# A decoder layer with masked attention: half of the causal masks written by ScalarE instead of TensorE, the rotation sum on GpSimd, and the moves of the split queries and keys issued part by part

### Which function is being tuned?

```python
# attention: 16 query heads, 4 key/value heads, head width 16, rotary positions
q = rope(x @ Wq + bq); k = rope(x @ Wk + bk); v = x @ Wv + bv
scores = einsum('bhtd,bhTd->bhtT', q, k) / sqrt(16) + where(causal, 0, -1e9)
attn = einsum('bhtT,bhTd->bhtd', softmax(scores), v) @ Wo + bo
x = layernorm(x + attn)
# one of four experts for each token, chosen by its token number (w[e] is 256 x 256)
x = layernorm(x + (silu(x @ w[e].T) * (x @ w[e].T)) @ w[e])
# last block: a shared feed-forward plus a scaled linear expert
shared = relu(x @ W_up.T) @ W_down.T
x = layernorm(x + shared + sum(softmax(top2(x @ W_gate.T))) * (x @ W_expert))
```

### What was edited?

- For batches 2 and 3 (step numbers from FILL_FROM = 24 on) the product of identity and mask is gone. ScalarE copies the mask (bf16) into the whole PSUM bank in a new step "mask", once VectorE has reduced the bank's previous content, and TensorE's max step waits for that copy (semaphore max_fill) and adds its products with start=False. The masks tensor grows by a block of zeros for this.
- The sum of the two rotated terms (qk_rot) moves from VectorE to GpSimd as a step "rot", with the same waits, for all four batches.
- The moves of batches 2 and 3, which were issued as one step after the low part was done, become three steps, one for each part, as those of batches 0 and 1 already were. Each of the three waits for the earlier user of the stacked tile.
- The lists of all five queues are ordered anew. Among other things the projections and rotations of batch 2 now stand ahead of the first max step of batch 0, and the moves of batch 2 stand before and after move_max of batch 1.

The diff; of the new lists only excerpts are shown:

```diff
@@ -66,6 +66,7 @@
 GROUPS = ((0, 1), (2,))
+FILL_FROM = 24
 RING = 22
...
     "sync": (
...
+        ("load_x", 0, 0), ("fetch", 2, 0), ("move_high", 0, 1), ("move_mid", 0, 1), ("move_mid", 0, 2),
+        ("move", 0, 1), ("move", 0, 2), ("move_high", 0, 2), ("move_high", 1, 0), ("move", 1, 0),
+        ("move_mid", 1, 0), ("zero", 0, 0), ("move_max", 0, 0), ("load_o", 0, 0), ("fetch_ex", 0, 0),
+        ("fetch_ex", 0, 1), ("fetch_ex", 0, 2), ("fetch_ex", 0, 3), ("fetch", 3, 0), ("fetch_ex", 0, 4),
+        ("fetch_ex", 0, 5), ("fetch_ex", 0, 6), ("move", 2, 0), ("move_max", 1, 0), ("move_high", 2, 0),
+        ("move_mid", 2, 0), ("fetch_ex", 0, 7), ("fetch_ex", 0, 8), ("fetch_ex", 0, 9), ("fetch_ex", 0, 10),
...
     "tensor": (
...
+        ("project", 0, 0), ("rank", 0, 0), ("project", 0, 1), ("project", 0, 2), ("project", 0, 3),
+        ("project", 1, 0), ("project", 1, 1), ("project", 1, 2), ("project", 1, 3), ("project", 2, 0),
+        ("project", 2, 1), ("project", 2, 2), ("max", 0, 0), ("max", 0, 1), ("slots", 0, 0), ("max", 0, 2),
+        ("max", 0, 3), ("max", 0, 4), ("max", 0, 5), ("max", 0, 6), ("max", 0, 7), ("max", 0, 8), ("max", 0, 9),
...
     "scalar": (
...
+        ("exp", 0, 10), ("exp", 0, 11), ("negate", 1, 0), ("kmove_mid", 2, 0), ("mask", 2, 0), ("mask", 2, 1),
+        ("heads_t", 0, 0), ("heads_t", 0, 1), ("exp", 1, 0), ("exp", 1, 1), ("exp", 1, 2), ("attn_t", 0, 0),
+        ("exp", 1, 3), ("exp", 1, 4), ("attn_t", 0, 1), ("exp", 1, 5), ("exp", 1, 6), ("exp", 1, 7), ("exp", 1, 8),
+        ("exp", 1, 9), ("mask", 2, 2), ("mask", 2, 3), ("exp", 1, 10), ("exp", 1, 11), ("mask", 2, 4),
+        ("high", 3, 0), ("mask", 2, 5), ("kmove_high", 3, 0), ("mask", 2, 6), ("mask", 2, 7), ("heads_t", 1, 0),
+        ("heads_t", 1, 1), ("mid", 3, 0), ("mask", 2, 8), ("mask", 2, 9), ("high", 3, 1), ("high", 3, 2),
+        ("attn_t", 1, 0), ("kmove", 3, 0), ("attn_t", 1, 1), ("mid", 3, 1), ("mid", 3, 2), ("mask", 2, 10),
+        ("mask", 2, 11), ("xg", 0, 0), ("xg", 0, 1), ("kmove_mid", 3, 0), ("mask", 3, 0), ("silu", 0, 0),
+        ("silu", 0, 1), ("negate", 2, 0), ("mask", 3, 1), ("hid_t", 0, 0), ("hid_t", 0, 1), ("mask", 3, 2),
+        ("mask", 3, 3), ("exp", 2, 0), ("exp", 2, 1), ("mask", 3, 4), ("y_ex", 0, 0), ("y_ex", 0, 1),
+        ("mask", 3, 5), ("xg", 1, 0), ("mask", 3, 6), ("xg", 1, 1), ("exp", 2, 2), ("exp", 2, 3), ("mask", 3, 7),
+        ("mask", 3, 8), ("silu", 1, 0), ("mask", 3, 9), ("exp", 2, 4), ("exp", 2, 5), ("mask", 3, 10),
...
     "vector": (
...
+        ("plan", 0, 0), ("rope", 0, 0), ("plan", 0, 1), ("rope", 0, 1), ("rope", 0, 2), ("rest", 0, 0),
+        ("rest", 0, 1), ("value", 0, 0), ("rope", 1, 0), ("rest", 0, 2), ("rope", 1, 1), ("rope", 1, 2),
+        ("value", 1, 0), ("rest", 1, 0), ("rest", 1, 1), ("rope", 2, 0), ("rope", 2, 1), ("rope", 2, 2),
+        ("rest", 1, 2), ("reduce", 0, 0), ("reduce", 0, 1), ("reduce", 0, 2), ("reduce", 0, 3), ("reduce", 0, 4),
+        ("reduce", 0, 5), ("reduce", 0, 6), ("reduce", 0, 7), ("reduce", 0, 8), ("reduce", 0, 9),
...
     "gpsimd": (
...
+        ("clear", 0, 0), ("rot", 0, 0), ("rot", 0, 1), ("rot", 0, 2), ("low", 0, 0), ("rot", 1, 0), ("rot", 1, 1),
+        ("low", 0, 1), ("low", 0, 2), ("rot", 1, 2), ("rot", 2, 0), ("x_bo", 0, 0), ("low", 1, 0), ("low", 1, 1),
+        ("low", 1, 2), ("rot", 2, 1), ("rot", 2, 2), ("x_bo", 1, 0), ("x_bo", 2, 0), ("low", 2, 0), ("low", 2, 1),
+        ("x_bo", 3, 0), ("low", 2, 2), ("causal", 0, 0), ("causal", 0, 2), ("causal", 0, 3), ("causal", 0, 5),
+        ("causal", 0, 6), ("causal", 0, 8), ("causal", 0, 9), ("causal", 0, 11), ("causal", 1, 0),
+        ("causal", 1, 2), ("causal", 1, 3), ("causal", 1, 5), ("causal", 1, 6), ("power1", 0, 0), ("causal", 1, 8),
...
@@ -245,10 +254,10 @@
 
 
         ident = sb("ident", [P, P])
-        masks = sb("masks", [P, 4 * P], BF16)
+        masks = sb("masks", [P, 5 * P], BF16)
         ident_bf = masks[:, 0:P]
-        causal = masks[:, P:2 * P]
-        before, ones = masks[:, 2 * P:3 * P], masks[:, 3 * P:]
+        causal, open_causal = masks[:, 2 * P:3 * P], masks[:, P:3 * P]
+        before, ones = masks[:, 3 * P:4 * P], masks[:, 4 * P:]
         tabs = sb("tabs", [P, 3 * S + 1 + NQB])
...
@@ -440,16 +449,13 @@
                     sp.wait_ge(s["v_mm"], b - 1)
                     sp.wait_ge(s["proj_mm"], 3 * (b - 1))
                     load(xt[:, :, c, :], xt_view[:, :, b, :], ld_xt[b])
-                elif name in ("move_high", "move_mid"):
-
-                    sp.wait_ge(s["hi_part" if name == "move_high" else "mid_part"], 3 * b + (i or NQB) + 1)
-                    parts_move(sp, b, i or 1, (0,) if name == "move_high" else (1,))
-                elif name == "move":
-                    sp.wait_ge(s["parts_done"], 3 * b + (i or NQB) + 1)
-
+                elif name in ("move_high", "move_mid", "move"):
+
+                    part = ("move_high", "move_mid", "move").index(name)
+                    sp.wait_ge(s[("hi_part", "mid_part", "parts_done")[part]], 3 * b + (i or NQB) + 1)
                     if b >= 2:
                         sp.wait_ge(s["score_mm"], UNITS * G * (b - 1) - (UNITS * G // 2 if i == 1 else 0))
-                    parts_move(sp, b, i or 1, (2,) if b < 2 else (0, 1, 2))
+                    parts_move(sp, b, i or 1, (part,))
                 elif name == "fetch_ex":
                     sp.wait_ge(s["plan_done"], PLANNED)
                     last_use = NTILE * b + i - RING
@@ -538,18 +544,22 @@
                     if i == UNITS * G // 2:
                         wait_moved(pe, b, 2)
                     n = UNITS * G * b + i
-                    if n >= 2:
+                    if n >= FILL_FROM:
+                        pe.wait_ge(s["max_fill"], n - FILL_FROM + 1)
+                    elif n >= 2:
                         pe.wait_ge(s["max_red"], n - 1)
                     ps = max_ps[n % 2]
                     if u == 0:
                         out = ps[:, :].rearrange("p (h k) -> p h k", h=R)
-                        pe.matmul(out, ident_bf[:, :], causal.unsqueeze(1).to_broadcast([P, R, P]), start=True, stop=False,
-                                  skip_group_check=True)
+                        if n < FILL_FROM:
+                            pe.matmul(out, ident_bf[:, :], causal.unsqueeze(1).to_broadcast([P, R, P]), start=True,
+                                      stop=False, skip_group_check=True)
                         hs, q0, nk = range(R), 0, P
                     else:
                         out = ps[:, :].rearrange("p (h k) -> p h k", h=2)
-                        pe.matmul(out[:, :, P:S], ident_bf[:, :], causal.unsqueeze(1).to_broadcast([P, 2, P]),
-                                  start=True, stop=False, skip_group_check=True)
+                        if n < FILL_FROM:
+                            pe.matmul(out[:, :, P:S], ident_bf[:, :], causal.unsqueeze(1).to_broadcast([P, 2, P]),
+                                      start=True, stop=False, skip_group_check=True)
                         hs, q0, nk = range(2 * (u - 1), 2 * u), P, S
                     for m, h in enumerate(hs):
                         last = pe.matmul(out[:, m, :], q_st[0:KQ, c, R * (g % 2) + h, g // 2, q0:q0 + P],
...
@@ -737,15 +749,13 @@
                             act.wait_ge(s["zeroed"], 16 * BY_DMA)
                     act.activation(probs[:, i, :], sc_ps[n % 2][:, :], ACT.Exp, scale=SCALE)\
                        .then_inc(s["exp_done"], 1)
-                elif name in ("kmove_high", "kmove_mid"):
-
-                    act.wait_ge(s["hi_part" if name == "kmove_high" else "mid_part"], 3 * b + 1)
-                    parts_move(act, b, 0, (0,) if name == "kmove_high" else (1,))
-                elif name == "kmove":
-                    act.wait_ge(s["parts_done"], 3 * b + 1)
+                elif name in ("kmove_high", "kmove_mid", "kmove"):
+
+                    part = ("kmove_high", "kmove_mid", "kmove").index(name)
+                    act.wait_ge(s[("hi_part", "mid_part", "parts_done")[part]], 3 * b + 1)
                     if b >= 3:
                         act.wait_ge(s["score_mm"], UNITS * G * (b - 2))
-                    parts_move(act, b, 0, (2,) if b < 2 else (0, 1, 2))
+                    parts_move(act, b, 0, (part,))
...
+                elif name == "mask":
+
+                    n = UNITS * G * b + i
+                    act.wait_ge(s["max_red"], n - 1)
+                    ps = max_ps[n % 2]
+                    if i % UNITS == 0:
+                        act.activation(ps[:, :].rearrange("p (h k) -> p h k", h=R),
+                                       causal.unsqueeze(1).to_broadcast([P, R, P]), ACT.Copy).then_inc(s["max_fill"], 1)
+                    else:
+                        act.activation(ps[:, :].rearrange("p (h k) -> p h k", h=2),
+                                       open_causal.unsqueeze(1).to_broadcast([P, 2, S]), ACT.Copy)\
```

(25 more changed lines are left out.)

### What does the profiler show before the change?

One profiled execution on the slowest core, in us unless ns is written; L12 is line 12 of the kernel. 1 busy time (PEld: TensorE's weight loads), 2 busy tenths in 40 slices (PEclk: granted clock), 3 DMA queues, 4 the chain that ended last, 5 costly groups with the idle time before them and its releaser, 6 DMA issues.

```text
span 170.9 us, 3354 instructions
## 1 busy us (share of the span) xinstructions
PE 143.6 (84%) x1026; PEld 90.1 (53%) x1026; DVE 116.9 (68%) x302; ACT 70.5 (41%) x162; POOL 70.8 (41%) x119
## 2 busy tenths in 40 slices
PE   6829968488798779977799999899997999999960
PEld 2527735144253464653664535563864666586840
DVE  1399899959998898975343705876459328668783
ACT  3013113012885954324255738965234545324220
POOL 8004013011659967924422442795436240532303
PEclk9985899759999999999759999999999999999997
DMA  4934488857906997199750879708597041000011
GB/s 124 270 115 111 113 187 184 157 201 205 329 31 147 130 349 242 62 202 174 254 146 2 250 202 321 245 7 264 149 290 262 29 151 33 4 31 31 0 61 61
DMA packets 22672, 26.16 MB, mean 153 GB/s; under 512 B 3200, under 2 KB 16128, under 8 KB 22656
## 3 DMA queue, kind: packets, MB, share of 16 engines
q1 hardware_dynamic: 20160, 23.60, 50.5%
q0 software_dynamic: 576, 1.57, 2.8%
q10 hardware_dynamic: 1920, 0.79, 2.2%
HBM read 17.99 MB, written 4.00 MB: 129 GB/s over the span
## 4 chain that ended last, share of the span: by engine, by line
PE 23%; issue 19%; POOL 11%; DVE 7%; DMA 6%; SPq 2%; ACT 1%; POOLq 1%; DVEq 0%
PE shared L408 6%; POOL rstd L1126 6%; PE shared L595 3%; PE sc_ps L584 3%; DMA q_st<-qk_parts 3%; POOL veps L1121 3%; PE max_ps L555 2%; PE shared L371 2%; DMA x_slots<-in_slots 2%; SPq L388 2%; DMA in_slots<-x,slot_at 1%; DVE stats L858 1%; POOL y_tok L1155 1%; PE max_ps L546 1%; DVE x L867 1%
## 5 line engine op out<-in xcount | busy, mean ns | idle before, releaser
L1001 DVE TENSOR_REDUCE mx<-max_ps 128x2 f32<-128x512 f32 (+1 forms) x48 | 31.4, 685 | 11.7 <-PE max_ps L555 11.3
L738 ACT ACTIVATE probs<-sc_ps 128x512 f32<-128x512 f32 x48 | 26.9, 597 | 14.3 <-PE sc_ps L584 14.2
L1163 POOL TENSOR_SCALAR_AFFINE_SELECT probs<-probs 128x512 f32<-128x512 f32 x32 | 20.6, 660 | 25.8 <-ACT probs L738 25.7
L408 PE MATMUL shared<-w_ex,xg 128*32 128x256 f32 x352 | 22.7, 381 | 0.2 <-ACT xg L821 0.2
L555 PE MATMUL max_ps<-k_st,q_st 96*128 96x128 bf16 (+1 forms) x128 | 20.6, 270 | 0.0
L1143 POOL TENSOR_TENSOR qk_parts<-qk_rest,qk_parts 128x256 bf16<-128x256 f32 (+1 forms) x12 | 8.1, 684 | 27.8 <-ACT qk_parts L759 27.8
L584 PE MATMUL sc_ps<-q_st,k_st 97*128 97x512 bf16 x48 | 17.8, 407 | 0.9 <-ACT probs L738 0.7
L1121 POOL TENSOR_SCALAR veps<-mv 128x1 f32<-128x1 f32 x24 | 6.2, 257 | 28.9 <-DVE mv L862 28.6
L408 PEld LDWEIGHTS shared<-w_ex,xg 128*32 128x32 f32 x352 | 11.7, 109 | 10.4 <-issue 3.4
L371 PE MATMUL shared<-xt,w_qk 128*128 128x256 f32 x48 | 14.7, 447 | 1.4 <-DMA w_qk<-in_w_qk 0.7
L555 PEld LDWEIGHTS max_ps<-k_st,q_st 96*128 96x128 bf16 x128 | 12.4, 107 | 4.5 <-issue 1.4
(11 more groups left out here) (103 smaller groups left out, 251.7 us busy)
## 6 DMA issues: line engine op xcount, KB each, us to landing
w_ex<-in_w_ex SPq DMA_DIRECT2D x44, 256.0 KB, 3.5
q_st<-qk_parts SPq DMA_DIRECT2D x18, 128.0 KB, 4.6
in_slots<-probs SPq DMA_DIRECT2D x3, 352.0 KB, 4.4
xt<-in_x_t SPq DMA_DIRECT2D x4, 256.0 KB, 4.0
x_bo<-in_x SPq DMA_DIRECT2D x1, 1024.0 KB, 6.2
out<-y_out SPq DMA_DIRECT2D x8, 128.0 KB, 1.7
k_st<-qk_parts ACTq DMA_DIRECT2D x24, 32.0 KB, 3.7
q_st<-qk_parts SPq DMA_DIRECT2D x12, 64.0 KB, 2.5
```

Of the source, the lines that this page charges most:

```text
L408: last = pe.matmul(ps[TS * t:TS * (t + 1), n * D:(n + 1) * D], lhs[:, k, TS * j:TS * (j + 1)], w_ex[:, (NTILE * b + j) % RING, k, :], star ...
L738: act.activation(probs[:, i, :], sc_ps[n % 2][:, :], ACT.Exp, scale=SCALE)\
L1001: dve.tensor_reduce(mx[:, c, int(u > 0), h:h + nh, g // 2], max_ps[n % 2][:, :].rearrange("p (h k) -> p h k", h=nh), AX.X, ALU.max).then_i ...
L1163: pool.affine_select(out=block_p, in_=block_p, compare_op=ALU.is_ge, fill=0.0, base=0, pattern=[[0, R], [1, P]], channel_multiplier=-1)\
```

### What were the times without the change?

| | |
|---|---|
| measured time, median of 3 runs | 173.99 us (173.3 to 178.7) |
| profiled execution: its own time, and the span of its profile | 172.99 us, 170.9 us |
| TensorE (PE) busy | 143.6 us, 84% of the span |
| VectorE (DVE) busy | 116.9 us, 68% |
| ScalarE (ACT) busy | 70.5 us, 41% |
| GpSimd (POOL) busy | 70.8 us, 41% |
| mean granted TensorE clock | 0.934 of full speed |
| row maxima on VectorE (L1001) | 48, 685 ns each |
| low part on GpSimd (L1143) | 12, 684 ns each, where the same-sized rotation sum on VectorE (L907) took a median of 426 ns |

### What did the forecast say?

TensorE was taken to bound the middle and VectorE the part before it; masks 3.7, sums 2.5 and moves 1, about 7 us, less 1 us for the longer loop, took 174 to 168 us, range 163.5 to 173.5 us.

### Faster or slower?

The kernel now needs 3.0% less time.

The changed kernel took 168.89 us (median of 4 runs, 168.21 to 171.24) against 174.13 us before, a ratio of 0.970 with a 95% interval of 0.962 to 0.978. Single executions of one kernel scatter, and those that took over 1.5% more than the fastest of their kernel are left out of the ratios here, but not of the medians.

What follows compares the result with a forecast made beforehand.

Steps and rivals of the forecast that it cites:

- The mask products give 3.5 to 4 us on TensorE's path: Max steps: removing 24 of 48 mask products frees 8.3 us of TensorE busy time, 3.5 to 4 us on its path.
- has room: ScalarE, busy 10.65 of 20 us, can take 24 mask copies, about 14 us spread over 50 us.
- the way to the other side: Mask copies behind waiting exponentials delay max steps, some 0.5 us in 12 pairs; with late sums about 176 us.
- The rotation sums give 2.5 us, the first max step about 1 us later: Before the middle: nine sums leave VectorE, about 4 us; GpSimd's hop starts first max step 1 us later; net 2 to 3.
- The moves give 1 us: Ahead of batches 2 and 3: earlier projections and moves by part take 2 to 4 us, mostly overlapping rotation; counted 1 us.
- The gap ahead of batch 3: A gap of 1.91 us ahead of batch 3's max steps, among the delays that earlier projections and moves by part should cut.
- The longer loop of each max bank costs 1 us: Each max bank's loop of reduction, copy and product gets longer, taking 1 us off the gain.
- The end, from 135 us on, stays as it is: The kernel's last stretch, from 135 us on, was expected to stay unchanged.

### Why was the prediction right in its total and wrong in most of its terms?

**The main cause.** The changed kernel is faster because its new lists come together with two of the three mechanisms, the moves issued part by part and the rotation sums on GpSimd. The new lists with none of the three took 182.4 us, 9 us slower than the 173.3 us of the kernel before beside it. In the new lists the moves by part are worth about 10 us (177.8 us with them merged behind the low part, 167.8 us with them by part, on another chip) and the sums 4.6 us (172.4 us with them back on VectorE). The masks on ScalarE gave nothing: with them back on TensorE the kernel took 166.95 us against 167.8 us. The two mechanisms added to the old lists took 174.9 us against 173.9 us, no gain as they were placed there; but there ScalarE waited for a late sum on GpSimd and then issued three of batch 3's moves ahead of batch 1's exponentials, which came 4.4 us late, so it is not shown that the two mechanisms need the new lists.

**The total.** 168 us was forecast, 168.89 us measured, inside the range of 163.5 to 173.5 us. That is luck in good part. The forecast added 3.7 us for the masks, 2.5 us for the sums and 1 us for the moves and took off 1 us; under the new lists the runs show about nothing, 4.6 us and 10 us, and 9 us lost by the lists themselves, which leaves 5.6 us of gain where 5.2 us were measured.

**"The mask products give 3.5 to 4 us on TensorE's path": this step failed, and it was the largest term.** TensorE's own time was estimated well. In the kernel before, where it is at full clock and not held up, a 512-column mask product starts 0.22 us ahead of the next matmul and a 256-column one 0.11 us (60.75 to 60.97 us, 61.19 to 61.30 us), so the 24 removed ones are worth an estimated 8 x 0.22 + 16 x 0.11 = 3.5 us:

```profile
60.75 0.38 PE L546 MATMUL max_ps<-masks 128*128 128x512 bf16 x1 [1.81 <-DMA q_st<-qk_parts]
60.97 0.39 PE L555 MATMUL max_ps<-k_st,q_st 96*128 96x128 bf16 x4
61.19 0.27 PE L551 MATMUL max_ps<-masks 128*128 128x256 bf16 x1
61.30 0.38 PE L555 MATMUL max_ps<-k_st,q_st 96*128 96x256 bf16 x2
```

What failed is that this time lay on the path, and that ScalarE "has room", taken from 10.65 us busy of 20. In batch 2's max steps VectorE was the full engine (busy 17.16 of 18 us from 58 to 76 us), and they took 17.6 us with the copies and 17.8 us with the masks back on TensorE. In batch 3's, ScalarE was busy 14.16 of 15 us with the copies (84 to 99 us) and TensorE waited 1.78 us for it; with the masks back on TensorE it waited 0.41 us, and the row maxima of batch 3 took 14.3 us instead of 15.8 us. The forecast had named these waits as the way to the other side. How much of the 1.5 us they are stays open, as TensorE was at half clock from 79.7 to 83.1 us in the profile with the copies and not in the one without. Beside it, the Trainium skill (PSUM — Partial Sum Buffer, The four PSUM rules) says that a write by ScalarE leaves the bank's accumulate bits as earlier matmuls set them, and advises to put a seed other than zero through TensorE; no run here separates that rule, but on time too TensorE was at least as good a place.

**"The rotation sums give 2.5 us, the first max step about 1 us later": size and mechanism were off.** Under the new lists they are worth 4.6 us. The first row maximum came 5.1 us later (26.8 us against 21.7 us), because the new lists put all rotations of batch 2 ahead of it, a part of the change that the forecast gave no price. With the sums back on VectorE it comes at 29.8 us, as VectorE goes from rotation work straight into its reductions. So the sums do not shorten the path of before: they pay for what the new lists lay on VectorE. The last row maximum of batch 1 came at 47.7 us before, at 51.9 us with the new lists and the sums on VectorE, and at 47.8 us with the sums on GpSimd. A sum took a median of 726 ns on GpSimd and 426 ns on VectorE, 1.7 times. The Trainium skill (GPSIMD Engine Reference, Elementwise — side-by-side cycle accounting) gives 1.96 times for an add of 2048 fp32 columns; with 256 columns the trace shows somewhat less, and it paid all the same, since GpSimd was not the full engine (8.33 of 15 us busy from 25 to 40 us).

**"The moves give 1 us": mis-sized by far.** The forecast expected the queries of batch 2 to land earlier, and they did, at 56.9 us in place of 60.7 us; the first row maximum of batch 2 came 3.3 us earlier. The gap ahead of batch 3 was to shrink too, and it stayed: 1.5 us in place of 1.9 us, each time until the last of that batch's queries had landed. What the forecast did not count is the cost of merged moves under the new lists. ScalarE issues the keys' moves, at about 0.6 us each of its own time. With the moves merged again, six of them stop ScalarE for 3.5 us at 51 us; and the keys and the queries of batch 3 land at 87.2 and 86.9 us, which puts its first row maximum at 88.0 us where it came at 80.6 us. The Trainium skill (DMA: Bandwidth & Descriptors, Issuing engines are not separate DMA queues) calls the issuing time of a DMA usually small beside the DMA; for one move here it is (0.6 us of some 3 us), but six in a row on an engine that computes are not. In the kernel before the same block of 3.80 us stood at 71.39 us, and ScalarE was busy only 7.04 of 20 us between 60 and 80 us there.

**"The longer loop of each max bank costs 1 us": not seen in batch 2, about that in batch 3.** The row maxima of batch 2 take 17.6 us, 4.4 us longer than the 13.2 us of before, but with the masks on TensorE they take as long (17.8 us). So that is not the copies; the new lists put projections and products of batch 1 among them. Those of batch 3 take 1.5 us longer with the copies, in one pair of profiles, with the half clock named above in one of them.

**"The end, from 135 us on, stays as it is": nearly.** From the first product with v of batch 3 to the end it took 54.6 us before and 53.2 us after; in all ten profiles it took 53.2 to 55.0 us.

What stays open is which list entries make the new lists worse by 9 us without the mechanisms and better with them, as their parts were not tried one by one, and what the two mechanisms would give in the old lists at better places.

### What carries over to other kernels?

When engines work through hand-ordered lists, price a mechanism under the lists it comes with, and undo it there: the moves by part, forecast at 1 us from the old lists, were worth about 10 us under the new ones. When a mechanism is added to the old lists for comparison, look at the trace for the step that it now holds up before calling it worthless. An engine's room is to be read in the stretch where the new work lands, after all else has moved, not from its share before. If a computing engine also issues DMAs, count each issue as its work (0.6 us here) and spread the issues between its steps.

### What was unexpected of the hardware?

Three things, by their numbers. A DMA issue on ScalarE's queue took about 0.6 us, and ScalarE computed nothing meanwhile (3.54 us idle, put down to "issue", before its first copy behind six of them).

TensorE's clock was at half (1.2 GHz) for very different times around the first max steps. In the kernel before it was from 32.3 to 39.2 us (not near 30 us), 6.8 us, behind a slice (29.9 to 34.2 us) in which TensorE was busy for 4 tenths. In the changed kernel it was 10.2 us in one profile and 13.7 us in the other. With the sums back on VectorE it was 20.5 us, and with none of the three mechanisms 20.5 and 23.9 us. With the sums on GpSimd and the moves merged it was 13.7 and 17.1 us. So it was longest where VectorE's list was fullest ahead of the first reduction, but it differs by 3.5 us between two profiles of one kernel, and no run separates it from the rest. TensorE was nearly full in part of these stretches (19.01 of 20 us busy from 30 to 50 us with the sums on VectorE, at a mean clock of 0.57), as slower matmuls are busy for longer.

And the kernel before itself scatters from 168.4 to 178.0 us over the three groups, more than the 5 us that this change gains, so single runs could have shown either sign.
